# Layer-1 attention of a two-layer network, written out in 64 steps by quads of heads, with the column sums as one plain-float product

## The edit

`attention1` is written out for all 64 steps, in four quads of heads: within a quad, group 0 of four heads, then group 1, and so on. The parts of eight heads' weights are held at once.

- The output projection accumulates the four heads of a quad in `psO`; VectorE adds `psO` to `s1` once in four steps (128x512, twice) instead of a scaled add in each step (128x256, four times).
- The column sums are one plain-float product of a 128x128 matrix of ones with `probs` (128x512), so that every partition holds them; the values are multiplied by them (`vals`) before they are split and projected.
- The high part of the weights is made by ScalarE, the low part by GpSimd; the low part of the values goes from VectorE to GpSimd, once a step.
- The column sums and value projection lag the scores by two steps, the output projection by three.
- Gathers take seven buffers and are all issued by step 58; VectorE mixes straight into `f`.
- The gate is a tanh form of silu, within the last steps; products, sums and stores of the first three groups fall in steps 51 to 66.
- The first four heads' weights are loaded at the start of the experts' stage. For room, some of the router's buffers share one tile with them.

```diff
@@ routed_experts, sync @@
+        for q in range(4):
+            sp.dma_start(raw[:, q], heads[q]).then_inc(routed["raw_in"][q % 2], 16)
@@ steps @@
+QUADS = 4
+STEPS = 64
+MIXED_BY = 58
+RECENT = 7
 class Step:
...
+    def __init__(self, n):
+        self.n = n
+        self.quad, self.g = n // 16, n % 16 // 4
+        self.head = 4 * self.quad + n % 4
+        self.slot = self.head % 8
+        self.turn = 4 * self.quad + self.g
+        self.opens, self.closes = n % 4 == 0, n % 4 == 3
+def gathers_by(n):
+    return 0 if n < 0 else min(128, -(-128 * (n + 1) // MIXED_BY))
+def source_of(m):
+    return 2 * (m // 16) + m % 2, m % 16 // 2
+def split_step(head):
+    return 16 * (head // 4 - 1) + 4 + 3 * (head % 4)
@@ gpsimd @@
-            pool.tensor_tensor(whi[:, par], raw[:, par], zeros[:, 0:raw.shape[2]], ALU.add).then_inc(whi_ok, 1)
-            pool.wait_ge(whi_ok, 2 * i + par + 1)
-            pool.tensor_tensor(wlo[:, par], raw[:, par], whi[:, par].bitcast(F32), ALU.subtract).then_inc(wlo_ok, 1)
+        def weights_lo(head):
+            pool.wait_ge(whi_ok, head + 1)
+            pool.tensor_tensor(wlo[:, head % 8], raw[:, head % 4], whi[:, head % 8].bitcast(F32), ALU.subtract).then_inc(wlo_ok, 1)
+        def values_lo(s):
+            pool.wait_ge(vshi_ok, s.n + 1)
+            pool.tensor_tensor(vslo[:], vs[:], vshi[:].bitcast(F32), ALU.subtract).then_inc(vslo_ok, 1)
...
+        for n in range(STEPS + 3):
+            if real(n - 3):
+                values_lo(real(n - 3))
+            for m in range(gathers_by(n - 1), gathers_by(n)):
+                gather(m)
+            for head in range(4, NH):
+                if split_step(head) == n:
+                    weights_lo(head)
@@ tensor @@
-            for c in range(4):
-                last = mm(psC[:, c:c + 1], probs[:, c // 2, P * (c % 2):P * (c % 2 + 1)], one[:], start=True, stop=True)
+            mm(psC[:], ones[:], probs[:], start=True, stop=True).then_inc(c_ok, 1)
...
+                last = split3(mm, psO[i // 2][:, 256 * (i % 2):256 * (i % 2) + 256], vshi[tok], vslo[tok], whi[wo], wlo[wo],
+                              s.opens and i % 2 == 0, s.closes, True)
...
+        for n in range(STEPS + 3):
+            if real(n):
+                queries(real(n))
+                keys(real(n))
+            if real(n - 2):
+                column_sums(real(n - 2))
+                values(real(n - 2))
+            if real(n - 3):
+                out_proj(real(n - 3))
+            if real(n):
+                scores(real(n))
@@ scalar @@
+        for n in range(STEPS + 3):
+            if real(n - 1):
+                exps(real(n - 1))
+            if 1 <= n + 1 < 4:
+                weights_hi(n + 1)
+            if real(n):
+                queries_hi(real(n))
+                keys_hi(real(n))
+            if real(n - 2):
+                copy_sums(real(n - 2))
+            if real(n - 1):
+                first_probs(real(n - 1))
+            if real(n - 2):
+                values_hi(real(n - 2))
+            for head in range(4, NH):
+                if split_step(head) == n:
+                    weights_hi(head)
+            if n in gate_step:
+                gate_tanh(gate_step.index(n))
@@ vector @@
-            for i in range(4):
-                dst = s1[:, 4 * s.g + i]
-                m = dve.scalar_tensor_tensor(dst, psO[i // 2][:, 256 * (i % 2):256 * (i % 2) + 256], csum[:, i:i + 1], dst, ALU.mult, ALU.add)
+            for h in range(2):
+                dst = tiles(s1, s.g, h)
+                if s.quad == 0:
+                    m = dve.tensor_copy(dst, psO[h][:])
+                else:
+                    m = dve.tensor_tensor(dst, psO[h][:], dst, ALU.add)
...
+            dve.tensor_tensor(vs[:], psV[:], csum[:], ALU.mult).then_inc(vs_ok, 1)
...
+        for n in range(STEPS + 4):
+            if real(n - 1):
+                row_max(real(n - 1))
+            if real(n - 4) and real(n - 4).closes:
+                accumulate(real(n - 4))
+            if 1 <= n + 1 < 4:
+                first_weights_lo(n + 1)
+            for m in range(gathers_by(n - 2), gathers_by(n - 1)):
+                mix_in(m)
+            if real(n - 1):
+                reciprocals(real(n - 1))
+            if real(n):
+                queries_lo(real(n))
+                keys_lo(real(n))
+            if real(n - 2):
+                scale_values(real(n - 2))
+            if real(n - 1):
+                add_probs(real(n - 1))
+            for g in range(4):
+                if n == gate_step[g] + 1:
+                    gate(g)
+                if n == 55 + 4 * g:
+                    product(g, 0)
+                    product(g, 1)
```

More of the change, by code:

```diff
@@ L1139, in back, with routed_experts @@
         return Tile(self.i, self.k - j)
-def routed_experts(nc, ctx, t, routed):
+def routed_experts(nc, ctx, t, routed, heads):
     def sb(name, shape, dt=F32):
@@ L1286, in _ @@
             sp.wait_ge(stored[q], 16 * (NBLK // 4))
-POOL_SUMS = 4
-class Step:
[L1295 to L1303, removed]
+        for q in range(2):
+            sp.wait_ge(routed["raw_in"][q], 32)
+QUADS = 4
+STEPS = 64
+MIXED_BY = 58
+RECENT = 7
+class Step:
+    def __init__(self, n):
[11 more added lines that the diff above has]
+    return 16 * (head // 4 - 1) + 4 + 3 * (head % 4)
 def attention1(nc, ctx, t, xhi, xlo, s1, f, x2, x2_dram, routed, args, out):
-    NH, NP = 16, 8
+    NH = 16
     SCALE = 128.0 ** -0.5
@@ L1341, in attention1 @@
[L1341 to L1356, removed]
@@ L1357, in attention1 @@
-    block = ctx.enter_context(nc.Block())
[L1359 to L1368, removed]
+    first = sb("probs_first", [P, 512])
+    probs = sb("probs", [P, 512])
+    ones = sb("ones", [P, P])
+    csum = sb("csum", [P, 512])
+    vs = sb("vals", [P, 512])
@@ new lines, in attention1 @@
+    vshi = sb("vals_hi", [P, 512], F32R)
+    vslo = sb("vals_lo", [P, 512], F32R)
+    yg = sb("yg", [P, RECENT, 256])
+    th = sb("th1", [P, 2, 512])
+    ps = lambda n: ctx.enter_context(nc.psum_tensor(n, [P, 512], F32))
+    psQ, psK, psV, psC = ps("psQ1"), ps("psK1"), ps("psV1"), ps("psC1")
+    psS, psO = [ps("psS10"), ps("psS11")], [ps("psO0"), ps("psO1")]
+    whi_ok, wlo_first, wlo_ok = (sem(n) for n in ("whi_ok", "wlo_first", "wlo_ok"))
+    q_ok, k_ok, qhi_ok, khi_ok, qlo_ok, klo_ok = (sem(n) for n in ("q_ok", "k_ok", "qhi_ok", "khi_ok", "qlo_ok", "klo_ok"))
@@ new lines, in attention1 @@
+    scores_ok, max_ok, exp_ok, rden_ok, first_ok, probs_ok, ones_ok = (
+        sem(n) for n in ("scores_ok", "max_ok", "exp_ok", "rden_ok", "first_ok", "probs_ok", "ones_ok"))
+    c_ok, csum_ok, v_ok, vs_ok, vshi_ok, vslo_ok, o_ok, acc_ok = (
+        sem(n) for n in ("c_ok", "csum_ok", "v_ok", "vs_ok", "vshi_ok", "vslo_ok", "o_ok", "acc_ok"))
+    gathered = [sem(f"gathered{i}") for i in range(RECENT)]
+    mixed, tanh_ok, gf_ok, prod_ok, pool_sum, dve_sum = (sem(n) for n in ("mixed", "tanh_ok", "gf_ok", "prod_ok", "pool_sum", "dve_sum"))
@@ L1370, in _, with real @@
+    x2_dma, out_stored = t["x2_dma"], sem("out_stored")
+    tiles = lambda z, g, h: z[:, 4 * g + 2 * h:4 * g + 2 * h + 2].rearrange("p t d -> p (t d)")
+    gate_step = (51, 55, 59, 61)
+    block = ctx.enter_context(nc.Block())
+    def real(n):
+        return Step(n) if 0 <= n < STEPS else None
     @block.sync
     def _(sp):
[L1372 to L1385, removed]
+        def load(head):
+            if head < 8:
+                sp.wait_ge(wlo_first, head - 3)
+            else:
+                sp.wait_ge(wlo_ok, head - 7)
+            sp.wait_ge(raw_in[head % 2], 16 * (head // 2))
+            sp.dma_start(raw[:, head % 4], args["heads"][head]).then_inc(raw_in[head % 2], 16)
@@ new lines, in store @@
+        def store(g, h):
+            dst = out.rearrange("(i p) d -> p i d", p=P)[:, 4 * g + 2 * h:4 * g + 2 * h + 2]
+            sp.dma_start(dst, f[:, 4 * g + 2 * h:4 * g + 2 * h + 2]).then_inc(out_stored, 16)
+        for head in range(4, 8):
+            load(head)
+        sp.dma_start(x2[:], x2_dram.rearrange("(i p) d -> p i d", p=P)).then_inc(x2_dma, 16)
+        for head in range(8, NH):
+            load(head)
+        for g in range(3):
+            for h in range(2):
+                sp.wait_ge(pool_sum, 2 * g + h + 1)
+                store(g, h)
@@ L1387, in _ @@
+        for h in range(2):
+            sp.wait_ge(dve_sum, h + 1)
+            store(3, h)
+        sp.wait_ge(out_stored, 16 * 8)
     @block.gpsimd
     def _(pool):
[L1389 to L1393, removed]
-            pool.tensor_tensor(whi[:, par], raw[:, par], zeros[:, 0:raw.shape[2]], ALU.add).then_inc(whi_ok, 1)
-            pool.wait_ge(whi_ok, 2 * i + par + 1)
-            pool.tensor_tensor(wlo[:, par], raw[:, par], whi[:, par].bitcast(F32), ALU.subtract).then_inc(wlo_ok, 1)
@@ L1398, in of_tile @@
[L1398 to L1443, removed]
-            pool.tensor_tensor(two(f, k), two(f, k), two(x2, k), ALU.add).then_inc(sum_ok, 1)
```

(224 more changed lines are left out.)

83 lines of the change are left out of this document (26 added, 57 removed).

## The program it belongs to

```python
# layer 1; xn = layernorm(x), 2048 tokens of 256, in batches of 256
qkv = xn @ w_qkv                           # 3 x 16 heads x 128
scores = einsum('bhqd,bhkd->bhqk', q, k) / sqrt(128)
probs  = softmax(scores, axis=-1)
values = einsum('bhqk,bhkd->bhkd', probs, v)  # q is summed away: v times a column sum
s = values @ w_o
# mixture of experts: each token takes 8 of 32 experts, plus a shared one
routed = (down[unsort].reshape(T, 8, 256) * tkw[..., None]).sum(axis=1)
g = silu(routed + shared)
x = x + s * g
```

## Where the time went without the edit

| | |
|---|---|
| time, median of 3 | 1408.08 us |
| profiled execution, its own time | 1412.6 us |
| its span in the trace | 1410.8 us |
| mean granted clock of TensorE | 0.942 of full |
| TensorE busy | 1250.9 us (89%) |
| VectorE busy | 1027.8 us (73%) |
| ScalarE busy | 688.0 us (49%) |
| GpSimd busy | 491.9 us (35%) |

### Its profile

One profiled execution on the slowest core, in us unless ns is written; L12 is line 12 of the kernel. 1 busy time (PEld: TensorE's weight loads), 2 busy tenths in 40 slices (PEclk: granted clock), 3 DMA queues, 4 the chain that ended last, 5 costly groups with the idle time before them and its releaser, 6 DMA issues. The chain is left out here.

```text
span 1410.8 us, 28967 instructions
## 1 busy us (share of the span) xinstructions
PE 1250.9 (89%) x8690; PEld 1147.7 (81%) x8691; DVE 1027.8 (73%) x2375; ACT 688.0 (49%) x2083; POOL 491.9 (35%) x486
## 2 busy tenths in 40 slices
PE   1599999999996678899999969999999999999995
PEld 0599999999996456799999858888888888888884
DVE  5366666666664697866666658888888888888888
ACT  2265656565563346344444435555555555455544
POOL 6111111111111323566666513333343334333432
PEclk8699999999998788999999989999999999999998
DMA  5220221122111900455555851111111111111102
GB/s 184 75 70 22 69 84 50 33 81 82 35 55 51 404 17 20 134 170 170 170 167 171 141 168 45 46 46 45 45 45 45 45 45 48 41 45 46 35 26 71
DMA packets 82475, 117.88 MB, mean 84 GB/s; under 512 B 12272, under 2 KB 66160, under 8 KB 82416
## 3 DMA queue, kind: packets, MB, share of 16 engines
q1 hardware_dynamic: 66528, 77.33, 16.4%
q0 software_dynamic: 13824, 37.77, 10.7%
q10 hardware_dynamic: 2064, 2.10, 0.4%
HBM read 81.50 MB, written 35.65 MB: 83 GB/s over the span
## 5 line engine op out<-in xcount | busy, mean ns | idle before, releaser
L1414 POOL DMA_INDIRECT yg<-y_scratch,gidx x128 | 122.4, 956 | 343.6 <-DVE mix L1585 321.0
L1518 ACT ACTIVATE e<-psS,negmax 128x256 f32<-128x256 f32 x256 | 118.0, 473 | 240.8 <-DVE negmax L1594 240.8
L1189 POOL DMA_INDIRECT xg<-xn_scratch,ids x160 | 154.3, 964 | 105.4 <-PE psXr L1202 89.6
L1211 PE MATMUL psGr<-xT,wgu 128*128 128x128 f32 x1280 | 172.0, 278 | 8.5 <-ACT xT L1231 7.2
L1211 PEld LDWEIGHTS psGr<-xT,wgu 128*128 128x128 f32 x1280 | 157.5, 194 | 11.0 <-ACT xT L1231 8.6
L582 POOL TENSOR_TENSOR hlo<-hid,hhi 128x256 fp32r<-128x256 f32 x64 | 47.2, 737 | 339.3 <-ACT hhi L393 339.3
L376 ACT ACTIVATE e<-psS,negmax 128x128 f32<-128x128 f32 x128 | 47.0, 368 | 161.0 <-DVE negmax L487 156.9
L1594 DVE TENSOR_REDUCE negmax<-psS 128x2 f32<-128x512 f32 x128 | 88.5, 691 | 48.6 <-PE psS L693 47.0
L1553 DVE SCALAR_TENSOR_TENSOR probs<-e,rden,probs_first 128x256 f32<-128x256 f32 x128 | 93.5, 771 | 21.0 <-ACT probs_first L1523 20.1
L1569 DVE SCALAR_TENSOR_TENSOR s<-psO,csum,s 128x256 f32<-128x256 f32 x256 | 106.2, 477 | 2.3
L1220 PE MATMUL psDr<-expert_w,hid_r 128*128 x320 | 96.5, 383 | 0.4 <-DVE hid_r L1265 0.4
(11 more groups left out here) (278 smaller groups left out, 4342.1 us busy)
## 6 DMA issues: line engine op xcount, KB each, us to landing
y_scratch<-y SPq DMA_DIRECT2D x160, 128.0 KB, 1.7
expert_w<-in_experts SPq DMA_DIRECT2D x4, 3072.0 KB, 24.9
raw_head<-in_heads SPq DMA_DIRECT2D x16, 512.0 KB, 3.3
q_stack<-qk_scratch SPq DMA_DIRECT2D x96, 64.0 KB, 2.5
k_stack<-qk_scratch SPq DMA_DIRECT2D x96, 64.0 KB, 2.3
qk_scratch<-qch SPq DMA_DIRECT2D x8, 512.0 KB, 3.0
qk_scratch<-kch SPq DMA_DIRECT2D x8, 512.0 KB, 3.2
xg<-xn_scratch,ids POOLq DMA_INDIRECT x160, 3.0
```

Of the source, the lines that this page charges most:

```text
L1189: pool.indirect_dma_start(xg[:, n % RING], None, routed["xn_dram"], bass.IndirectOffsetOnAxis(ap=ids[:, n:n + 1], axis=0)).then_inc(gather ...
L1211: m = pe.matmul(psG[b.k % 2][:, P * j:P * (j + 1)], wgu[:, b.k % 2, 256 * c + P * j:256 * c + P * (j + 1)], xT[:, b.k % 2, c * P:(c + 1) * ...
L1414: pool.indirect_dma_start(yg[:, q], None, routed["y_dram"], bass.IndirectOffsetOnAxis(ap=gidx[:, s.par, 2 * s.g + j:2 * s.g + j + 1], axis ...
L1518: m = act.activation(e[:, c], psS[b][:, 256 * i:256 * i + 256], ACT.Exp, bias=negmax[:, c:c + 1], accum_out=den[:, c:c + 1])
```

## Expected

TensorE was taken to bound the attention: first product at 829 us, 506 for 64 steps, 8 for filling, 17 for draining and the end, 3 for stalls, sum 1363 us; range 1348 to 1386 us.

## Measured

Run time went down by 3.9%.

After the change the kernel takes 1355.24 us (median of 4 runs, 1353.04 to 1355.65); before it took 1409.12 us (median of 4, 1405.96 to 1412.36). The ratio is 0.9614, 95% interval 0.9589 to 0.9640: 54 us, or 3.9%, less.

The account below looks back on a forecast made before the run.

Parts of the forecast that it names:

- 59 us lie above its undisturbed steps: TensorE's 64 attention steps before: 8.80 us each against 7.88 undisturbed; 59 us missing, 3.7 us for each of 16 heads.
- as a wait and as half the clock behind it: Attention before, once a head: column sums wait 1.45 us for probs beside GpSimd's operations, then TensorE's clock is 0.50.
- several microseconds of slack: Attention after: column sums two steps late give probs this slack, so the wait goes away.
- A stall of a weight split: Attention after: VectorE held up by GpSimd's weight split should fit into the slack of probs.
- 64 steps at 7.9 us: TensorE's attention steps after the change: 64 x 7.9 = 506 us.
- the 1.05 us of the eight short records: Column sums in each step: the one plain-float product was counted at the 1.05 us of the records it replaces.
- 3 us at the start: Start of attention: weights already in SBUF save an estimated 3 us, so the first product comes at 829 us.
- 8 us for filling: Start of attention: filling the deeper pipeline, with holes and the lower clock, costs about 8 us.
- 8 for draining: End of attention: draining the last step's longer chain leaves TensorE waiting about 8 us.
- 3 for stalls: Attention after: 3 us added for stalls that remain.
- 9 behind the last product: End of kernel: final add, product, sum and store of one group take about 9 us, where 15 us lay before.
- The way to a slower kernel: GpSimd subtracting every step holds VectorE up 1.8 us in all 64: 115 us more, about 1478 us; slower, chance 0.04.

Follow-up runs that it names:

- New order alone: Kernel before, with VectorE's probs behind the next step's low part of the keys and TensorE's column sums behind the next scores: 1387.15 us, ratio 0.9829.

## Looking back

### Why the prediction was right in time and where a step of it missed

The main cause, with its number: in the kernel before, GpSimd split the next head's weights in two operations back to back, 2.4 us each, once a head. They held up `probs`, VectorE's operation on the probabilities that TensorE's column sums wait for. TensorE stood idle for 1.45 us and then ran at half its clock for about 3.4 us. With those operations cut to 8 columns and everything else as before, the kernel took 1360.6 us instead of 1411.7 us; the whole change took 1355.2 us.

- *TensorE bounds the attention, and 59 us lie above its undisturbed steps, 3.7 us in each of 16 heads.* The first half is right. TensorE's stretch fell from 563.5 to 515.7 us; in the 470 us from 850 to 1320 us it was idle for 1.0 us, at a granted clock of 1.00, or 2.4 GHz. The price of one split is right too, but not the count. The kernel before has 15 such waits, and making 14 of the splits short took 50.5 us out of the stretch, 3.6 us each. The other 8 to 9 us of the 59 are the first, shorter wait and the first and last steps.
- *The loss comes from GpSimd's two-input operations, as a wait and as half the clock behind it.* Right: 20.6 us of idle time and about 23 us of clock came back in a stretch of 470 us. In one such place of the kernel before, GpSimd's second operation ran from 1098.50 to 1100.93 us. The `probs` operation that began at 1098.63 us took 2.58 us instead of 0.48 and ended 0.28 us after it. VectorE's operations that read one side from PSUM kept their 0.69 us beside GpSimd's. The Trainium skill, page "SBUF — State Buffer", section "Who interferes with whom", states that a VectorE instruction with two SBUF inputs contends with a GpSimd instruction that reads SBUF; by its section "Summary: rules for kernel authors" the second one to start is blocked until the first has ended. In the steady steps only `probs` and the mixing have two SBUF inputs (the mixing weighs the gathered rows of the expert outputs), and in the traces only these two are stretched.
- *The column sums come two steps late, so `probs` has several microseconds of slack, and that takes the wait away.* This is the step that missed. It gave all to the lag and passed over the high part of the weights, which the change moves to ScalarE. That part alone, in the kernel before, brought 1370.0 us, 39 of the 54 us, since the one operation that was left met the mixing and not `probs`. In the kernel after it is the same: no `probs` operation takes over 0.49 us, so no split uses the slack that was forecast for it. That the whole wait went all the same is in part luck: the reason that was given is not the one that the traces show. New order alone, without the move and without longer lags, brought 1387.2 us, 25 us less than before. Each alone recovers part, and they overlap. The place of the column sums still counts in the new structure: one step behind and right ahead of the scores, they waited for an undisturbed `probs` in every step, and the kernel took 1395.5 us, at 8.35 us a step. How much of this is the lag and how much the place was not tested.
- *VectorE loses the four scaled adds.* True, and worth nothing: with an add in every step the kernel took 1354.8 us.
- *A stall of a weight split should fit into the slack.* Right, but it is the mixing that is stalled, and there is less room than it sounds. One split, with the low part of the values behind it, stretched three mixing operations to 4.18 us, and TensorE did not wait. With the low part of each head's weights written twice the kernel took 1378.7 us, 23 us more. That came not by VectorE but because GpSimd's queue then delivered the low part of the values 1.73 us late, 12 times.
- *64 steps at 7.9 us, 506 us, with the plain-float product at the 1.05 us of the eight short records.* The step is 7.83 us, so 501 us. The 1.05 us belong to records right behind a hole. In an undisturbed step the eight short records, which start at 1091.79 us, put off what follows by about 0.89 us, and the one plain-float product puts it off by about 0.86 us (estimates from the distances of starts). So the product costs about what it replaces, and the 5 us are 64 times the 0.02 us of rounding 7.88 up and the 0.05 us by which the new step is shorter.
- *3 us at the start, first product at 829 us.* From the experts' last copy to the first product it took 5.0 us after 8.2 us, so the 3 us were right. The first product came at 830.8 us, because the experts' last copy ended 1.9 us later.
- *8 us for filling, 8 for draining, 3 for stalls, 9 behind the last product.* Filling, draining and stalls together took 14.6 us (515.7 less 501.1) where 19 were counted, and the end took 6.6 us where 9 were. With the 5 us of the steps, and against them 1.8 us at the start, this makes 10 us from the forecast sum of 1363 us to the span of 1353.1 us. The measured time is 2 us above the span, so the forecast missed by 8 us; in part that is luck of terms that cancel.
- *The way to a slower kernel, GpSimd subtracting in every step.* It did not happen. The low part of the values (1.3 us) starts mostly beside the row maximum, which reads PSUM and kept its 0.69 us. The mixing behind it took 731 ns on average after 480 ns. But of its 128 operations 102 were not stretched. 12 met a weight split and took 2.1 us each on average, and 14 met the low part of the values, 1.4 us each, most of them right behind such a split. That had slack.

What stays open: why the clock fell behind the holes of the kernel before and not behind others. With the splits cut short, the one full split that was left made a hole of only 0.95 us, and the clock fell behind it. In the kernel with the low part written twice 12 holes of 1.73 us left it at 1.00. The products at the hole's end differ, which was not tested: the holes with a fallen clock end with the eight one-column products of the column sums, those of 1.73 us with products of 256 columns. Holes of up to 0.5 us ahead of the same eight products left the clock at 1.00. And the 8.17 us of the merely reordered step is put down to the longer chain by reading the timeline, not by an experiment.

### What to carry to other kernels

When one engine's operation is stretched, look at what stands behind it in its in-order queue, and which of that the bounding engine waits for; moving one colliding operation to an engine that is idle can be worth most of a rewrite. Give a stretched operation slack of a whole step only after asking what the same change puts into the other engine's queue: here GpSimd's queue became the next limit. Test a bundle by its parts: here one part alone, the high part of the weights on ScalarE, gave 39 of 54 us, and another, the rarer adds, gave nothing.

### What the runs showed of the hardware

- GpSimd's 128x1024 two-input operation takes 2.4 us and was hardly disturbed by VectorE (2.39 to 2.51 us), while VectorE's 128x256 operation on two SBUF inputs went from 0.48 to 2.59 us beside it. Operations of VectorE with an input in PSUM, and the reduction of PSUM, were not lengthened (0.69 us for 128x512).
- In the kernel before, TensorE's granted clock fell behind a hole of 1.45 us and a second one of 0.22 us. The stretches below (columns: TensorE's busy time and instructions, then the clock, the DMA share and GB/s) and the one from 1104.00 to 1105.70 us, at 0.50, come to 3.4 us at half the clock:

```profile
1098.90:1100.60 1.70, 0.92 (x8) 1.00 0.00 0
1100.60:1102.30 1.70, 1.03 (x8) 1.00 0.20 36
1102.30:1104.00 1.70, 1.48 (x9) 0.71 0.74 272
1105.70:1107.40 1.70, 1.70 (x7) 0.79 0.33 96
```

- The clock also fell behind a single hole of 0.95 us. It stayed at 1.00 behind holes of 1.73 us in the kernel with the low part of the weights written twice, behind holes of 0.42 us once a head, and with a wait of 0.31 us or more in every step of 8.35 us (TensorE busy 191.8 of 200 us). A hole's length alone did not tell the clock here.
